# The last cross-attention head: outputs and sums in two banks of their own, a shared bank copied by VectorE, and a second pair of probability chunks for the head ahead of it

## The edit

- Head 15 writes outputs to bank 4 and denominators to bank 5 (neither is needed for maxima any more) instead of bank 7. Chunks 0 to 5 go into its sum; chunks 6 and 7 get denominators of their own.
- Bank 7, which holds head 14, is copied by VectorE instead of ScalarE.
- For head 14, VectorE adds chunks 5 and 6 into `p_pair` as a second pair, and GpSimd makes four additions instead of five.
- TensorE's order in head 15 is by single chunks; two `keep_busy` matmuls follow the first two scores, and the product of head 14's sum comes after the first values and the third scores.
- Outputs and sums of head 15 are copied and transposed separately; the groups of the outputs are added ahead of the sums.

```diff
@@ gpsimd
+            def sum_chunks_in_two_pairs(h, p):
+                for n, c in enumerate(SUM_CHUNKS[1:4]):
+                    if c == 3:
+                        pool.wait_ge(pair_done, h + 1)
+                    else:
+                        pool.wait_ge(exp_done, 8 * h + c + 1)
+                    pool.wait_ge(sums_used if n == 0 else sums_done, h - 1 if n == 0 else NSUMS * h + n)
+                    nc.gpsimd.tensor_tensor(p_sum[:, p, :], p_ring[:, 0, :] if n == 0 else p_sum[:, p, :],
+                                            p_pair[:] if c == 3 else p_ring[:, c % 4, :],
+                                            ALU.add).then_inc(sums_done, 1)
+                pool.wait_ge(pair_done, h + 2)
+                pool.wait_ge(sums_done, NSUMS * h + 3)
+                nc.gpsimd.tensor_tensor(p_sum[:, p, :], p_sum[:, p, :], p_pair[:],
+                                        ALU.add).then_inc(sums_done, NSUMS - 3)
...
-            sum_chunks(H - 2, 0)
+            sum_chunks_in_two_pairs(H - 2, 0)
@@ scalar
-            exponentials(H - 1)
-            evacuate_output(H - 1)
+            exponentials(H - 1, last=True)
+            act.wait_ge(pv_done, 8 * H)
+            nc.scalar.copy(o_t[:, 0:N], last_outputs()).then_inc(ot_evac, 1)
+            act.wait_ge(sums_used, H)
+            nc.scalar.copy(o_t[:, N:2 * N], last_sums()).then_inc(ot_evac, 1)
@@ vector
+            def normalize_last_output():
+                h = H - 1
+                dve.wait_ge(merge_done, h + 1)
...
+                order.step(nc.vector.tensor_reduce(added, groups, axis=AX.X, op=ALU.add))
+                dve.wait_ge(merge_done, h + 2)
...
+            def add_second_pair(h):
+                dve.wait_ge(exp_done, 8 * h + 7)
+                dve.wait_ge(sums_done, NSUMS * h + 2)
+                nc.vector.tensor_tensor(p_pair[:], p_ring[:, 1, :], p_ring[:, 2, :], ALU.add).then_inc(pair_done, 1)
...
-            add_last(0)
-            add_last(1)
+            dve.wait_ge(sums_used, H - 2)
+            add_last(0, 1)
+            dve.wait_ge(sums_used, H - 1)
+            nc.vector.tensor_copy(o_t[:], bank(7)).then_inc(ot_evac, 1)
+            dve.wait_ge(exp_done, 8 * (H - 1) + 4)
+            dve.wait_ge(sums_done, NSUMS * (H - 1))
+            nc.vector.tensor_tensor(p_pair[:], p_ring[:, 2, :], p_ring[:, 3, :], ALU.add).then_inc(pair_done, 1)
+            dve.wait_ge(pair_done, H + 1)
+            add_last(1, 3)
+            add_last(2, 4)
+            add_last(3, 5)
             normalize_output(H - 2)
             output_maximum(1, H - 2, H - 1)
-            for n in range(2, NSUMS):
-                add_last(n)
-            normalize_output(H - 1)
+            normalize_last_output()
@@ tensor
             def last_head(h, p, loads):
-                for i in range(4):
-                    scores(h, p, loads, 2 * i)
-                    scores(h, p, loads, 2 * i + 1)
-                    if i == 0:
-                        summed_denominators(h - 1, 1 - p)
-                    if i == 2:
-                        merge(h - 1, last_two=True)
-                    if i > 0:
-                        values(h, p, loads, 2 * i - 2)
-                        values(h, p, loads, 2 * i - 1)
-                for c in (CHUNKS - 2, CHUNKS - 1):
-                    values(h, p, loads, c)
-                summed_denominators(h, p)
...
+                score(0)
+                score(1)
+                keep_busy(2, 5)
+                value(0)
+                score(2)
+                summed_denominators(h - 1, 1 - p)
+                score(3)
+                value(1)
+                score(4)
+                value(2)
+                score(5)
+                value(3)
+                score(6)
+                value(4)
+                score(7)
+                value(5)
+                merge(h - 1, last_two=True)
+                value(6)
+                value(7)
+                pe.wait_ge(sums_done, NSUMS * h + 4)
+                last_denominators(p_sum[:, p, :], stop=True).then_inc(sums_used, 1)
...
-            keep_busy(2, 3)
-            merge(H - 1, last_two=True)
+            keep_busy(4, 3)
+            merge_last()
```

More of the change, by code:

```diff
@@ L50 @@
 SUMS_BEFORE = (-2, -1, 0, None, 1, 1, None, None)
+LAST_IN_SUM = (0, 1, 2, 3, 4, 5)
 MAX_ROWS = 2
@@ L396, in maximum_row_bank, with last_outputs, last_sums @@
             return bank(5)[SPLIT_ROWS:SPLIT_ROWS + MAX_ROWS, 0:N]
+        def last_outputs():
+            return bank(4)[:, 0:N]
+        def last_sums():
+            return bank(5)[:, 0:N]
         def merge_bank():
@@ L703, in maximum_row, with exponentials @@
                 nc.scalar.copy(q_stack[p][SPLIT_ROWS:SPLIT_ROWS + MAX_ROWS, :], maximum_row_bank()).then_inc(mrow_ready, 1)
-            def exponentials(h, first=False):
+            def exponentials(h, first=False, last=False):
                 for c in range(CHUNKS):
-                    if c == 4 and not first:
+                    if c == 4 and not first and not last:
                         evacuate_output(h - 1)
@@ L711, in exponentials @@
                     summed = SUMS_BEFORE[c]
-                    if summed is not None:
+                    if last and c in (1, 2):
+                        act.wait_ge(pair_done, h + 1)
+                    elif summed is not None:
                         wait(act, sums_done, NSUMS * h + summed)
                     elif c >= 6:
-                        act.wait_ge(pair_done, h + 1)
+                        act.wait_ge(pair_done, h + 2 if last else h + 1)
                     nc.scalar.activation(p_ring[:, c % 4, :], ps[:, 2 * (c % 2):2 * (c % 2) + 2, :].rearrange(
@@ L1025, in normalize_output @@
                                                    op0=ALU.mult, op1=ALU.add).then_inc(o_done, 1)
+            def normalize_last_output():
+                h = H - 1
+                dve.wait_ge(merge_done, h + 1)
+                groups = merge_bank()[:, 0:N].rearrange("p (t g d) -> p t d g", t=NT, d=DH)
+                added = merge_bank()[:, N:N + NT * DH].rearrange("p (t d) -> p t d", t=NT)
+                order.step(nc.vector.tensor_reduce(added, groups, axis=AX.X, op=ALU.add))
+                dve.wait_ge(merge_done, h + 2)
+                sums = bank(4)[:, 0:N].rearrange("p (t g d) -> p t d g", t=NT, d=DH)
+                order.step(nc.vector.tensor_reduce(den[:], sums[:, :, 0, :], axis=AX.X, op=ALU.add))
+                order.step(nc.vector.reciprocal(r_den[:], den[:]))
+                for t in range(NT):
+                    nc.vector.scalar_tensor_tensor(out=o_all[:, t, bass.ts(h, DH)], in0=added[:, t, :],
+                                                   scalar=r_den[:, t:t + 1], in1=bv_row[:, bass.ts(h, DH)],
+                                                   op0=ALU.mult, op1=ALU.add).then_inc(o_done, 1)
             def output_maximum(part, first, last):
@@ L1049, in head @@
                     chunk_maxima(h + 2, 0, 1)
+                else:
+                    add_second_pair(h)
                 if not first:
@@ L1063, in _, with add_last @@
             output_maximum(0, 0, H - 2)
[L1065 to L1075, removed]
+            def add_last(n, chunk):
+                dve.wait_ge(exp_done, 8 * (H - 1) + chunk + 1)
+                dve.wait_ge(sums_done, NSUMS * (H - 1) + n)
                 nc.vector.tensor_tensor(p_sum[:, 1, :], p_ring[:, 0, :] if n == 0 else p_sum[:, 1, :],
-                                        p_pair[:] if c == 3 else p_ring[:, c % 4, :],
+                                        p_pair[:] if chunk == 3 else p_ring[:, chunk % 4, :],
                                         ALU.add).then_inc(sums_done, 1)
-            add_last(0)
-            add_last(1)
+            dve.wait_ge(sums_used, H - 2)
[9 more added lines that the diff above has]
+            add_last(3, 5)
             normalize_output(H - 2)
             output_maximum(1, H - 2, H - 1)
-            for n in range(2, NSUMS):
-                add_last(n)
-            normalize_output(H - 1)
+            normalize_last_output()
             output_maximum(2, H - 1, H)
@@ L1409, in merge, with merge_last @@
                 last.then_inc(merge_done, 1)
+            def merge_last():
+                pe.wait_ge(o_done, NT * (H - 1))
+                for u, to in enumerate((merge_bank(), bank(4))):
+                    pe.wait_ge(ot_evac, H + u)
+                    for t in range(NT):
+                        last = nc.tensor.transpose(to[:, at128(t)], o_t[:, u * N + t * P:u * N + (t + 1) * P], ident[:])
+                    last.then_inc(merge_done, 1)
             def scores(h, p, loads, c):
@@ L1495, in head, with last_values @@
                     maxima(h + 2, p, after_loads, 2, 3)
-            def last_head(h, p, loads):
-                for i in range(4):
-                    scores(h, p, loads, 2 * i)
-                    scores(h, p, loads, 2 * i + 1)
-                    if i == 0:
```

(34 more changed lines are left out.)

## What the kernel has to compute

```python
q = _qdq(x) @ _qdq(wq).T + bq                       # [256, 512], int8 fake-quant
k, v = split(cond @ wkv.T + bkv)                    # [4096, 512] each
attn = softmax(einsum('bnhd,bmhd->bhnm', q, k) * scale)
o = einsum('bhnm,bmhd->bnhd', attn, v).reshape(B, N, C)
out = _qdq(o) @ _qdq(wp).T + bp                     # needs the row maximum of |o| over all heads
```

## The kernel as it stood

| | |
|---|---|
| median of 3 runs | 620.76 us (617.9 to 622.6) |
| the profiled execution | 621.35 us |
| its span | 619.5 us |
| PE busy | 594.8 us (96%) |
| DVE busy | 387.1 us (62%) |
| ACT busy | 305.4 us (49%) |
| POOL busy | 226.6 us (37%) |
| mean granted TensorE clock | 0.989 |

### Profiler output for the unedited kernel

How to read it: one execution, slowest core, us unless ns; L and a number is a source line. 1 busy time by engine, 2 the same in 40 slices (tenths; PEclk the granted TensorE clock), 3 DMA queues, 4 the chain that set the end, 5 groups by cost and what they waited for, 6 DMA issues and landing times. The chain is left out here.

```text
span 619.5 us, 12268 instructions
## 1 busy us (share of the span) xinstructions
PE 594.8 (96%) x4264; PEld 472.6 (76%) x4264; DVE 387.1 (62%) x699; ACT 305.4 (49%) x440; POOL 226.6 (37%) x111
## 2 busy tenths in 40 slices
PE   8989999999999999999999999978799899999997
PEld 7867788888887676666666766655698789799996
DVE  3996531430344898988998989956754244376562
ACT  4544233233233665666655666653248668644441
POOL 0000200000011887888888888860001554400000
PEclk9999999999999999999999999987999899999999
DMA  8873655524549666655666666500041324155410
GB/s 300 297 234 129 183 187 161 203 70 164 205 122 288 151 167 167 165 148 148 151 174 164 166 171 160 144 2 2 1 145 59 136 78 195 69 180 195 173 63 35
DMA packets 29758, 92.19 MB, mean 149 GB/s; under 512 B 5472, under 2 KB 9568, under 8 KB 23008
## 3 DMA queue, kind: packets, MB, share of 16 engines
q1 hardware_dynamic: 28480, 89.67, 48.0%
q10 hardware_dynamic: 1248, 2.10, 0.9%
HBM read 65.02 MB, written 18.35 MB: 135 GB/s over the span
## 5 line engine op out<-in xcount | busy, mean ns | idle before, releaser
L982 DVE TENSOR_REDUCE m_part<-ps 128x1 f32<-128x512 f32 x240 | 152.6, 683 | 18.9 <-PE ps L1321 18.3
L716 ACT ACTIVATE p_ring<-ps 128x1024 f32<-128x1024 f32 x128 | 125.6, 1023 | 68.7 <-PE ps L1431 32.6
L589 POOL TENSOR_TENSOR p_sum<-p_sum,p_ring 128x1024 f32<-128x1024 f32 x45 | 107.1, 2380 | 4.1
L1321 PE MATMUL ps<-k_stack,q_max 96*128 96x512 f32 x240 | 92.3, 432 | 0.5 <-issue 0.3
L1419 PEld LDWEIGHTS ps<-q_stack,k_stack 98*128 98x128 f32 x512 | 77.2, 193 | 12.5 <-ACT p_ring L716 4.1
L1419 PE MATMUL ps<-q_stack,k_stack 98*128 98x256 f32 x512 | 85.3, 291 | 0.0
L1431 PE MATMUL ps<-p_ring,v_head 128*32 128x256 f32 x1024 | 70.1, 389 | 1.9 <-ACT o_t L698 1.7
L1321 PEld LDWEIGHTS ps<-k_stack,q_max 96*128 96x128 f32 x240 | 42.3, 188 | 24.5 <-issue 13.8
L937 DVE SCALAR_TENSOR_TENSOR kl_buf<-ps,biases,kh_buf 128x512 fp32r<-128x512 f32 x32 | 23.6, 747 | 55.9 <-ACT kh_buf L670 55.5
L315 DVE TENSOR_TENSOR l_ring<-f_ring,h_ring 128x2048 fp32r<-128x2048 f32 x22 | 50.2, 2287 | 12.5 <-ACT h_ring L311 12.5
L343 PE MATMUL ps<-xt_h,h_ring 128*128 128x256 f32 x200 | 56.8, 284 | 0.0
(11 more groups left out here) (194 smaller groups left out, 1070.5 us busy)
## 6 DMA issues: line engine op xcount, KB each, us to landing
f_ring<-stream SPq DMA_DIRECT2D x29, 1024.0 KB, 4.9
k_stack<-kh_scratch SPq DMA_DIRECT2D x60, 256.0 KB, 4.5
kh_scratch<-kh_buf SPq DMA_DIRECT2D x32, 256.0 KB, 5.6
kl_scratch<-kl_buf SPq DMA_DIRECT2D x32, 256.0 KB, 5.8
v_head<-v_all SPq DMA_DIRECT2D x16, 512.0 KB, 4.0
k_stack<-kl_scratch SPq DMA_DIRECT2D x30, 256.0 KB, 4.1
v_all<-stream SPq DMA_DIRECT2D x4, 256.0 KB, 4.9
f_ring<-stream SPq DMA_DIRECT2D x4, 256.0 KB, 5.5
```

Source lines behind the costliest of these rows:

```text
L589: nc.gpsimd.tensor_tensor(p_sum[:, p, :], p_ring[:, 0, :] if n == 0 else p_sum[:, p, :], p_pair[:] if c == 3 else p_ring[:, c % 4, :], ALU ...
L716: nc.scalar.activation(p_ring[:, c % 4, :], ps[:, 2 * (c % 2):2 * (c % 2) + 2, :].rearrange("p b n -> p (b n)"), ACT.Exp, scale=XSCALE).th ...
L982: nc.vector.reduce_max(m_part[:, j // NT, j % NT:j % NT + 1], maximum_bank(j), AX.X).then_inc(max_read, 1)
L1321: nc.tensor.matmul(maximum_bank(j), q_max[p][0:SPLIT_ROWS, at128(j % NT)], k_stack[p][0:SPLIT_ROWS, j // NT * D:(j // NT + 1) * D], start= ...
```

## Timing with the edit

The kernel now needs 1.0% less time.

The changed kernel takes 615.22 us (median of 18 runs, 612.14 to 617.46) against 621.68 us for the kernel before (median of 18 runs, 617.9 to 625.33). The ratio is 0.9897, with a 95% interval of 0.9875 to 0.9919: faster by about 1%, 6.5 us.

The account below looks back on a forecast made before the run. Head 15 was taken as bound by handovers before, by TensorE's work after: 4.9 + 3.9 + 1.9 + 1.5 us, then tail 1.9 and handovers 0.8, ending at 425.6 us, a 7.5 us gain. Forecast 613.2 us, within 610.5 to 617.5.

Parts of the forecast that it names:

- the fallen clock: Head 15 in the old kernel: TensorE's clock falls after its 2.42 us wait, to 0.65 on average, 0.50 from 420 to 424 us.
- TensorE would keep its full clock: Head 15 in the changed kernel: TensorE expected to stay at full clock, so that its own work is the bound.
- GpSimd's sum would be ready earlier and nobody would wait for it: Head 15's start: head 14's sum ready near 412.4 us, with values, scores and fillers ahead of its product in TensorE's order.
- VectorE's additions would leave the path: Head 15's end: three additions (3.88 us) held back the last denominators; they move ahead and end near 420.5 us.
- The sum: Head 15 from first scores to last row maximum: TensorE's work, tail and handovers end at 425.6 instead of 433.1 us.
- TensorE's work: Head 15: eight score chunks 4.9 us, eight value chunks 3.9, four products with ones 1.9; with extras, ending near 422.9 us.
- fillers, transposes and the first wait: Head 15: these, the wait being for the first exponential, add an estimated 1.5 us to TensorE's work.
- the tail: Head 15's end: copy, two transposes, division and maximum take about 1.9 us; handovers may add 0.8 us.
- The way to no gain: Head 15: clock falls to 0.50 all the same; work takes 21.4 us plus tail, ending near 435 us; kernel 622.5 us.

## Looking back

### Why the prediction was right, and where its sum was off

Forecast were 613.2 us, within 610.5 to 617.5, for a kernel that then stood at 620.8; measured were 615.22 against 621.68 us. Direction and mechanism were right; the gain was put 1 us too high. The forecast named the fallen clock but put no size on its share; the runs do.

**The main cause.** The kernel became faster by 6.5 us because the last head no longer makes TensorE stand still: the waits themselves and the half clock that followed them are both gone. Before, TensorE waited 2.42 us for GpSimd's last addition and later 1.75 us for ScalarE's copy of the shared bank, and its mean clock over head 15 was 0.77; after, it is 1.00. The second wait in the kernel before:

```profile
419.18 1.94 PE L1431 MATMUL ps<-p_ring,v_head 128*32 128x256 f32 x16 [1.75 <-ACT o_t L698]
```

From head 15's first scores to the last part of the row maximum ("the stretch") the time went from 22.37 to 15.75 us. Runs divide these 6.62 us, going step by step from the old kernel to the new one. "Old start" means that GpSimd makes all five additions for head 14 and TensorE takes the product of their sum ahead of head 15's first values, so that it waits about 2.4 us again:

| kernel | stretch, us | step | what the step is |
|---|---|---|---|
| before | 22.37 | | |
| before, waits filled with idle matmuls | 19.32 | -3.05 | full clock, same waits |
| new kernel, old start, wait filled | 17.36 | -1.96 | own banks, VectorE's copy, order by single chunks, new end |
| new kernel | 15.75 | -1.61 | product of head 14's sum behind other work, second pair |

The sizes depend on the path: in the new order, with the old start, the clock is worth 1.36 us and not 3.05, where only the first wait is left (18.72 us without fillers, 17.36 with them). Each is one trace. The whole kernel's ratios give the same order but are too wide to confirm the sizes: against the kernel before, the filled waits alone are worth 1.8 us (0.3 to 3.2), the new kernel with the old start and its wait filled 3.8 us (1.7 to 5.9), the new kernel 6.4 us (5.0 to 7.8). The middle step was not divided by a run of its own. The traces place it ahead of the last exponential: the last exponential ends 13.86 us after the first scores with the waits filled and 12.01 us in the new kernel with the old start, 1.85 of the 1.96 us, while from there to the end both take about 5.4 us. In the first, the values start at 7.55 us, behind the copy of the shared bank; in the second at 4.11 us, in a bank of their own. Which of bank, copy and order makes how much of it stays open.

**TensorE would keep its full clock: right.** Over head 15 it is 1.00. The Trainium skill ("TensorE: Matmul & The Clock Gate", section "What's actually happening") says that the throttled state is the default and activity releases it; the traces agree, with 0.50 after the 2.42 us wait and 1.00 where the same wait was filled with idle matmuls.

**GpSimd's sum would be ready earlier and nobody would wait for it: right, with a smaller part for the second pair than the text gave it.** It was forecast 1.7 us after the first scores and came at 2.17 us, because the pair took 1.83 us and not 1.22. TensorE asks for the sum at 3.09 us, so that cost nothing. With GpSimd's five additions put back the stretch grew by 0.58 us only.

**VectorE's additions would leave the path: right, and worth little.** They end 1.55 us ahead of the product. The forecast named them as one of the handovers that bound the head, since they stood last in the chain of waits; taking them away from the end of the old kernel alone gained 0.55 us, with a ratio of 0.9995 [0.9971, 1.0018]. TensorE was only 0.42 us ahead of them before:

```profile
429.53 0.64 PE L1445 MATMUL ps<-p_sum,ones_col 128*32 128x256 f32 x8 [0.42 <-DVE p_sum L1076]
```

**The sum: the end of the stretch was forecast 14.9 us after the first scores and came at 15.75.** That is the miss, and with it a gain of 7.5 us was forecast and 6.5 us measured. TensorE's work became the bound, as forecast, but two terms were too small. The first is TensorE's work, priced at 0.61 us for a chunk of scores and 0.48 us for a chunk of values. Those are the lengths of rows in which two chunks of scores (1.22 us) or four of values (1.93 us) follow each other, divided by the number of chunks. The new order changes between the two kinds at every chunk. The chain of waits of the new kernel (start, length, what) shows what they cost in turns:

```profile
418.26 0.67 PE ps L1481 x4
418.93 0.57 PE ps L1565 x8
...
424.38 0.43 PE ps L1577 x8
424.81 0.43 PE ps L1565 x8
425.24 0.86 PE ps L1577 x16
426.11 1.09 PE ps L1301 x8
427.20 0.23 PE ps L1470 x2
```

A chunk takes 1.24 us where 1.09 was forecast; where values and denominators follow each other, eight matmuls take 0.43 us. In the chain of the old kernel with its waits filled, which takes its chunks by twos, two chunks of scores took 1.15 us:

```profile
418.91 1.15 PE ps L1419 x8
```

If the first of them took 0.67 us as in the new kernel, the second took 0.48: the change of kind costs, not the scores. Over the head, scores came to 5.25 us (4.9 forecast), values to 4.5 us (3.9) and the products with ones to 1.9 us as forecast. With fillers, transposes and the first wait 0.3 us cheaper than estimated, TensorE's last product ends 12.8 us after the first scores, not 12.2. The second term is the tail, forecast at 1.9 us plus 0.8 us of handovers. From the end of the last product to the end of the stretch it takes 2.95 us, as long as before (2.93 us). Copying and transposing the outputs ahead of the sums should have shortened it, but four fillers (the 1.09 us line, L1301) now stand in TensorE's queue between the product and the transposes (L1470). ScalarE's copies are ready at 425.68 us (outputs) and 426.54 us (sums), the product ends at 426.10 us, and all four transposes start only at 427.03 us; VectorE, idle until then, goes on at 427.52 us. That the fillers cost 0.5 us or more here is an estimate from these times and wasn't tried.

**The way to no gain** that the forecast named was a clock that falls all the same, with the kernel at 622.5 us. It didn't come, and it was priced too high: with the old start the clock did fall in the new order, but was back at 1.00 after about 4 us, and the kernel was still faster than before (ratio 0.9948 [0.9926, 0.9969]).

### What to carry to other kernels

A wait of TensorE can cost more than its length: here, filling two waits with idle matmuls and changing nothing else gave back 3 us of the stretch. Real work in the wait is better than fillers, since it takes the wait away as well, and once the order supplies it, fillers add little: without the two at the head's start the stretch took 15.76 us instead of 15.75, and the four at its end seem to stand in the way.

The last step of a chain of waits is not what the kernel would gain by removing it. Look for the next engine behind it: here TensorE was, and taking VectorE's additions off the old kernel's end gave 0.55 us.

Price alternating kinds of matmul by rows where they alternate, not by rows of long runs.

### What the runs showed of the hardware

- Scores (98 rows by 128 columns of weights) and values (128 by 32) cost 0.67 and 0.57 us a chunk where they take turns. Two chunks of scores in a row cost 1.15 us, and values next to denominators, whose weights have the same shape, 0.43 us. By these numbers a change of kind costs between 0.1 and 0.2 us (an estimate).
- A wait of TensorE of 2.42 to 2.44 us at head 15's start was followed by a granted clock of 0.50 in all three traces that have it. Waits of 0.50 and 0.64 us at the same place were not, each in one trace. With the old start in the new order the clock was 0.59 on average from 413.40 to 417.60 us and 1.00 behind it; in the kernel before, which has another wait of 1.75 us, it was still 0.50 from 420 to 424 us.
- An addition of two 128x1024 f32 tiles on VectorE took 1.83 us where its first 0.76 us lay beside an addition of GpSimd (1.84 us in the trace without the two fillers, with the same overlap), and 1.22 us without one. The Trainium skill ("GPSIMD Engine Reference", section "1. Specifications") lists the SBUF interfaces of GpSimd as shared with VectorE, with contention for instructions with two SBUF inputs; the 0.61 us fit that.
- The clock also falls in stretches that the change doesn't touch, and not in every execution. From 200 to 205 us it was 0.66 in one of eight traces. In the self-attention, from 470 to 490 us, it was 0.91 in six of eight, old kernel and new; in the kernel before, TensorE had no wait above 1.3 us between 470 us and the fall. Of the other two, one fell to 0.89 between 430 and 445 us, and one has no such fall at all, that of the new kernel with GpSimd's five additions put back. It has the shortest span, 611.3 us, and from the end of the stretch to the end of the span it takes 184.87 us, against 186.40 us before. So one execution's time says little about a gain of a few us.
